# Last stage of a four-layer network: turns, logits and gates of a sequence placed elsewhere among the first two experts

## The chip, the cores and the metric

One core of one Trainium2 chip. The metric is device time in microseconds (us) of one execution; the median of the runs counts. Engines: TensorE (PE, its weight loads PEld), VectorE (DVE), ScalarE (ACT), GpSimd (POOL), SyncE (SP, which issues the DMAs).

## The reference, cut to what matters

Input x is (B = 4 sequences, T = 1024 rows, D = 128), fp32. Four layers follow each other, each as x + norm(layer(norm(x))). The change lies in the last one, a mixture of 16 experts of which each row takes 3:

```python
raw_gate = softmax(einsum('btd,de->bte', x, gate))           # 16 logits a row
_, topk_idx = top_k(raw_gate, 3)
gate_topk = mask * raw_gate                                  # the three largest, scaled to sum 1
gate_topk = gate_topk / max(sum(abs(gate_topk)), 1e-12)
hidden = relu(einsum('btd,edh->bteh', x, W1) + b1)           # 128 -> 256, each of 16 experts
expert_out = einsum('bteh,ehd->bted', hidden, W2) + b2       # 256 -> 128
return einsum('bte,bted->btd', gate_topk, expert_out)
```

All 16 experts are computed for all rows, and the gate of an expert that is not chosen is zero.

## The kernel before

Stages A, B and C are the first three layers; stage D (`stage_d`, from L2028) is the last one. Each engine has its own list of instructions, written out by hand, and works through it in order; semaphores tie the lists together. Stage C leaves x in X3 and its own results in Y, and has begun norms that stage D finishes.

Stage D keeps 32 blocks of 128 rows in on-chip memory, 8 to a sequence (NJ). Experts are taken two at a time (an inner index a of 0 or 1), and the rows in 8 groups of 512, two to a sequence, so that a pair of experts is 16 steps p. A step is `up` (4 matmuls into PH: both halves of the hidden layer), `relu` (ACT, two activations into HT), `down` (16 matmuls into PY) and `accumulate` (DVE, four operations that add the gated result to acc). HT, PY and the halves of PH are double-buffered: `up(p)` waits for relu(p-2), `relu(p)` for down(p-2), `down(p)` for relu(p) and accumulate(p-2). On PE, `down(p-1)` follows `up(p)`.

The first pair of experts is written out (`FIRST` orders its steps by sequence: steps 4b to 4b+3 belong to sequence b, first both groups of expert 0, then both of expert 1), the others run in a loop. Among the first pair stands what each sequence b needs once:

- norms: (4, b) is the norm of x ahead of this layer, (3, 3) the norm behind stage C for the last sequence. DVE `begin` (statistics), ACT `seeds`, DVE `end`, ACT `write` in two halves of four blocks. Norm (4, 3) needs POOL's addition to x (L2118), and this needs norm (3, 3) written.
- `turn_x(b)` (PE, L2147, two groups of four transposes) once the norm (4, b) is written; `x_copy(b)` (ACT, L2231) into xT; `logit(b)` (PE, L2154); `gate_max(b)` (DVE, L2350 and L2351); `gate_exp(b)` (ACT, L2248); `gates(b)` (DVE, L2356 to L2378, 31 operations that each wait for the one before).
- `turn_g(b)` (PE, L2162), `g_copy(b)` (ACT, L2237) into gT, `bias(b)` (PE, L2170: gates times b2), `b_copy(b)` (ACT, L2243), which gives acc its first value. `accumulate` of a sequence's first steps waits for it (`acc_ready`).

The results of `turn_x`, `logit`, `turn_g` and `bias` go to two banks in turn (PT, L2077), seven uses for a sequence; `bank_free` (L2126) makes a use wait until the use two ahead of it has been read.

PE's order of before (L2201 to L2212): turn_x(0) and logit(0) stand ahead; then, for each b, turn_x(b) and logit(b) (b > 0) ahead of step 4b; the steps 4b to 4b+3; and turn_g(b), bias(b) behind `up` of the last of them, step 4b+3. ACT's list (L2269 on) and DVE's (L2399 on) are written out to fit it. SP loads the weights of the second pair when the last `down` of the first pair that reads expert 0 (step 13) and expert 1 (step 15) is done.

Of the kernel before, what the change touches and what calls it, by code (L numbers as in the profile page):

```python
# [2022 lines left out]
def stage_d(nc, sem, X3, Y, identf, gate, W1, b1, W2, b2, order_dram, out_dram):  # L2023
# [13 lines left out]
    with ExitStack() as ctx:  # L2037
# [35 lines left out]
        block = ctx.enter_context(nc.Block())  # L2073


        USES = [(b, k) for b in range(B) for k in range(7)]
        bank = lambda b, k: PT[(7 * b + k) % 2]  # L2077
        xs, ys, accs = (lambda q: X3[:, q, :]), (lambda q: Y[:, q, :]), (lambda q: acc[:, q, :])

        ORDER = [(4, 1), (4, 2), (3, 3), (4, 3)]  # L2080
# [43 lines left out]
        @block.tensor  # L2124
        def _(pe):
            def bank_free(b, k):  # L2126

                n = 7 * b + k - 2
                if n < 0:
                    return  # L2130
                pb_, pk = USES[n]
                if pk < 2:
                    pe.wait_ge(xT_ready, 2 * pb_ + pk + 1)
                elif pk == 2:
                    pe.wait_ge(shifted, pb_ + 1)
                elif pk < 5:
                    pe.wait_ge(gT_ready, 2 * pb_ + pk - 2)
                else:
                    pe.wait_ge(acc_ready, 2 * pb_ + pk - 4)

            def turn_x(b):
                if b > 0:
                    pe.wait_ge(ln.written, ORDER.index((4, b)) + 1)
                for g in range(2):
                    bank_free(b, g)
                    for u in range(4):
                        ins = pe.transpose(bank(b, g)[:, u * P:(u + 1) * P], Y[:, b * NJ + 4 * g + u, :], identf[:, :])  # L2147
                    ins.then_inc(turned, 1)

            def logit(b):  # L2150
                pe.wait_ge(xT_ready, 2 * b + 2)
                for n in range(NJ):
                    t0 = (b * NJ + n) * P
                    ins = pe.matmul(bank(b, 2)[:, n * NE:(n + 1) * NE], xT[:, t0:t0 + P], wg[:, :], start=True, stop=True)  # L2154
                ins.then_inc(logits, 1)

            def turn_g(b):
                pe.wait_ge(g_ready, b + 1)
                for g in range(2):
                    bank_free(b, 3 + g)  # L2160
                    for u in range(4):
                        ins = pe.transpose(bank(b, 3 + g)[0:NE, u * P:(u + 1) * P], G[:, b * NJ + 4 * g + u, :], identf[:, :])  # L2162
                    ins.then_inc(g_turned, 1)

            def bias(b):
                for g in range(2):
                    pe.wait_ge(gT_ready, 2 * b + g + 1)
                    for u in range(4):
                        t0 = (b * NJ + 4 * g + u) * P
                        ins = pe.matmul(bank(b, 5 + g)[:, u * P:(u + 1) * P], gT[:, t0:t0 + P], b2r[:, :], start=True, stop=True)  # L2170
                    ins.then_inc(bias_mm, 1)


            def up(t2, w32, p, k=None):
                a, g = (p if k is None else k) // NG, (p if k is None else k) % NG
                if g == 0:
                    pe.wait_ge(w_in[a], w32)
                for c in range(NC):
                    pe.wait_ge(h_ready, t2 + 2 * p + c + 1)
                    pe.matmul(PH[2 * (p % 2) + c][:, :], w1[:, a, c * P:(c + 1) * P], xT[:, g * FG:(g + 1) * FG],  # L2180
                              start=True, stop=True).then_inc(up_mm, 1)

            def down(t, t2, p, k=None):
                a = (p if k is None else k) // NG
                pe.wait_ge(h_ready, t2 + 2 * p + 6)
                pe.wait_ge(added, t + p + NG - 1)
                for u in range(4):
                    for c in range(NC):
                        ins = pe.matmul(PY[p % 2][:, u * P:(u + 1) * P], HT[:, p % 2, c, u * P:(u + 1) * P], w2[:, a, c, :],  # L2189
                                        start=(c == 0), stop=(c == NC - 1))  # L2190
                ins.then_inc(down_mm, 1)

            pe.sem_inc(down_mm, NG + 1)
            turn_x(0)
            pe.wait_ge(c_in, 64)
            for c in range(NC):
                ins = pe.transpose(PH[0][:, c * NE:(c + 1) * NE], b1r[:, c * P:(c + 1) * P], identf[0:NE, 0:NE])
            ins.then_inc(b1_turned, 1)
            logit(0)
            pe.wait_ge(b1_ready, 1)  # L2200
            for b in range(B):  # L2201
                if b > 0:
                    turn_x(b)
                    logit(b)
                for p in range(4 * b, 4 * b + 4):
                    up(0, 32, p, FIRST[p])
                    if p == 4 * b + 3:
                        turn_g(b)
                        bias(b)
                    if p > 0:  # L2210
                        down(0, 0, p - 1, FIRST[p - 1])
            down(0, 0, EG - 1, FIRST[EG - 1])  # L2212

            with pe.Fori(1, NE // 2) as i:
                t, t2, w32 = pe.snap(i * EG), pe.snap(i * (2 * EG)), pe.snap(i * 32 + 32)
                up(t2, w32, 0)
                for k in range(EG):
                    if k + 1 < EG:
                        up(t2, w32, k + 1)
                    down(t, t2, k)  # L2220

        @block.scalar
        def _(act):
# [3 lines left out]
            def x_copy(b):  # L2227
                for g in range(2):
                    act.wait_ge(turned, 2 * b + g + 1)
                    t0 = (2 * b + g) * FG  # L2230
                    act.copy(xT[:, t0:t0 + FG], bank(b, g)[:, :]).then_inc(xT_ready, 1)  # L2231
# [13 lines left out]
            def gate_exp(b):  # L2245
                act.wait_ge(shifted, b + 1)
                r = slice(b * NJ, (b + 1) * NJ)
                act.activation(G[:, r, :], G[:, r, :], ACT.Exp).then_inc(gate_exped, 1)  # L2248
# [10 lines left out]
            def first(p):  # L2259
                relu(0, 0, 0, p, FIRST[p])  # L2260

            def seeds(n):
                ln.seeds(act, step, ORDER.index(n), n[1] * NJ, NJ)

            def write(n, h):
                ln.write(act, ORDER.index(n), xs if n[0] % 2 == 0 else ys, ys, n[1] * NJ, NJ, (h * NJ // 2, (h + 1) * NJ // 2))
# [8 lines left out]
            gate_exp(0)  # L2275
            first(0)
            write((4, 1), 0)
            first(1)
            write((4, 1), 1)
            first(2)  # L2280
            first(3)
            g_copy(0)
            b_copy(0)
            x_copy(1)
            seeds((4, 2))
            gate_exp(1)
            first(4)
            write((4, 2), 0)
            first(5)
            write((4, 2), 1)  # L2290
            seeds((3, 3))
            first(6)
            write((3, 3), 0)
            first(7)
            write((3, 3), 1)
            g_copy(1)
            b_copy(1)
            x_copy(2)
            gate_exp(2)
            seeds((4, 3))  # L2300
            first(8)
            write((4, 3), 0)
            first(9)
            write((4, 3), 1)
            first(10)
            first(11)
            g_copy(2)
            b_copy(2)
            x_copy(3)
            gate_exp(3)  # L2310
            for p in range(12, 16):
                first(p)
            g_copy(3)
            b_copy(3)
            with act.Fori(1, LASTI) as i:
                t, t2, e0 = act.snap(i * EG), act.snap(i * (2 * EG)), act.snap(i * 2)
                for k in range(EG):
                    relu(t, t2, e0, k)
# [14 lines left out]
        def _(dve):  # L2333
# [9 lines left out]
            def end(n):  # L2343
                ln.end(dve, step, ORDER.index(n), n[1] * NJ, NJ)
# [51 lines left out]
            def first(p):  # L2396
                accumulate(0, 0, p, FIRST[p])
# [3 lines left out]
            gate_max(0)  # L2401
            end((4, 1))
            gates(0)
            first(0)
            first(1)
            begin((4, 2))
            first(2)
            gate_max(1)
            end((4, 2))
            begin((3, 3))  # L2410
            first(3)
            gates(1)
            end((3, 3))
            for p in range(4, 7):
                first(p)
            begin((4, 3))
            gate_max(2)
            end((4, 3))
            first(7)
            gates(2)  # L2420
            for p in range(8, 11):
                first(p)
            gate_max(3)
            first(11)
            gates(3)
            for p in range(12, 16):
                first(p)
            with dve.Fori(1, LASTI) as i:
                t, e0 = dve.snap(i * EG), dve.snap(i * (2 * NBLK))
# [104 lines left out]
```

## Time and profile before

| | |
|---|---|
| median of 3 runs | 4348.81 us (4348.29 to 4357.59) |
| the profiled execution | 4360.05 us, span of its instructions 4358.0 us |
| mean granted PE clock | 0.935 of full |
| busy over the span | PE 3810.0 us (87%), DVE 3596.5 (83%), POOL 2885.4 (66%), ACT 2798.6 (64%) |
| stage D, from the first `turn_x` to the end | 3831.4 to 4358.0 us |
| its first pair of experts, steps 0 to 15 | 3838.4 to 3947.4 us |

Times in the rows are from the start of the span. A matmul on PE is pipelined, so a group's printed length overlaps the next by 0.1 to 0.2 us, and an idle time is from that end. fp32 matmuls are recorded as two passes (an up of two matmuls as x4, a down of eight as x16). The granted clock is the share of full speed that TensorE was given: 1.00 is 2.4 GHz and 0.50 is 1.2 GHz. "Waited for" names the instruction that ended an idle time.

### The profile page before, as it was taken

Reading aid. Unit: us, or ns where it says so; the run is one execution under the profiler, and the core shown is the slowest. Engines: PE = TensorE matmul, PEld = TensorE weight load, DVE = VectorE, ACT = ScalarE, POOL = GpSimd, SP = SyncE. Lnnn points to the kernel's source line nnn. Section 1 sums busy time; section 2 is a strip of 40 time slices with the busy share of each in tenths; the row PEclk is TensorE's granted clock in tenths of the full one; section 3 lists DMA queues with packets and bytes.
Section 4 is the critical chain, followed back from the end, with each engine's and each line's share of the span. In section 5 each row is a group of like instructions: output and inputs, shape, how many; then the busy total and the mean of one; then the engine's idle time right before and its main releaser. Section 6 shows DMA issues by size and latency. Waiting matters only on the chain. (4 is left out here: it accounts for less than half of the span.)

```text
span 4358.0 us, 106169 instructions
## 1 busy us (share of the span) xinstructions
PE 3810.0 (87%) x39573; PEld 2687.7 (62%) x39573; DVE 3596.5 (83%) x7969; ACT 2798.6 (64%) x5651; POOL 2885.4 (66%) x2913
## 2 busy tenths in 40 slices
PE   1002699999999999999999999999999998889998
PEld 1001377765777667775677756777477775667776
DVE  8989599988999889997999979999799986653334
ACT  2001588866888678885788858887588874543334
POOL 5955599966999479993999929998399970000000
PEclk7555799999999999999999999999999998989999
DMA  0010111111111111111111111111011110000000
GB/s 22 0 38 20 56 37 40 41 56 30 41 41 38 49 35 41 41 41 41 44 37 41 41 41 45 41 41 61 20 41 41 41 31 22 1 6 10 10 10 24
DMA packets 82229, 147.40 MB, mean 34 GB/s; under 512 B 30618, under 2 KB 54356, under 8 KB 79828
## 3 DMA queue, kind: packets, MB, share of 16 engines
q1 hardware_dynamic: 81748, 140.97, 11.0%
q8 instruction: 304, 4.98, 0.5%
q14 instruction: 177, 1.45, 0.1%
HBM read 33.91 MB, written 6.29 MB: 9 GB/s over the span
## 5 line engine op out<-in xcount | busy, mean ns | idle before, releaser
L794 POOL TENSOR_TENSOR b_qk<-b_qk,b_m 128x512 f32<-128x512 f32 x768 | 973.9, 1277 | 328.6 <-DVE b_m L1410 319.3
L801 POOL TENSOR_TENSOR b_qk<-b_qk,b_rn 128x512 f32<-128x512 f32 x768 | 776.6, 1042 | 79.4 <-DVE b_rn L1432 69.3
L887 PE MATMUL b_PQ<-b_wqkv,b_xst 128*128 128x512 f32 x1536 | 791.7, 598 | 37.8 <-POOL b_xst L789 23.6
L1407 DVE TENSOR_TENSOR b_qk<-b_PQ,b_tab 128x512 f32<-128x512 f32 x768 | 529.1, 689 | 111.9 <-ACT b_sq L1173 96.2
L1209 ACT COPY b_PTz<-b_PT 64x512 f32<-64x512 f32 x768 | 443.8, 578 | 239.4 <-PE b_PT L929 234.7
L1173 ACT ACTIVATE b_sq<-b_PQ 128x512 f32<-128x512 f32 x768 | 459.9, 599 | 175.0 <-DVE b_ss L1415 117.5
L905 PEld LDWEIGHTS b_PT<-identf,b_qk 128*128 128x128 f32 x3072 | 370.3, 141 | 318.8 <-issue 293.5
L1410 DVE TENSOR_TENSOR b_m<-b_PQ,b_tab 128x512 f32<-128x512 f32 x768 | 523.1, 681 | 0.0
L1415 DVE TENSOR_REDUCE b_ss<-b_sq 128x8 f32<-128x512 f32 x768 | 503.4, 676 | 0.0
L905 PE MATMUL b_PT<-identf,b_qk 128*128 128x128 f32 x3072 | 472.8, 277 | 3.8 <-ACT b_qTz L1181 2.2
L1181 ACT COPY b_qTz<-b_PT 64x512 f32<-64x512 f32 x768 | 441.2, 574 | 16.2 <-PE b_PT L905 11.5
L817 POOL TENSOR_TENSOR b_Sm<-b_Sm,b_rinv 128x512 f32<-128x512 f32 x384 | 399.1, 1044 | 30.2 <-DVE b_rinv L1455 29.6
L811 POOL TENSOR_TENSOR b_Sm<-b_Sm,b_mx 128x512 f32<-128x512 f32 x384 | 399.6, 1042 | 23.3 <-DVE b_mx L1449 23.3
L893 PE MATMUL b_PQ<-b_wqkv,b_xst 128*128 128x512 f32 x768 | 399.7, 602 | 17.3 <-DVE b_m L1410 17.3
L917 PE MATMUL b_PS<-b_kT,b_qTz 128*64 128x64 f32 x12288 | 400.4, 223 | 0.3 <-ACT b_kT L1188 0.3
L948 PEld LDWEIGHTS b_PO<-b_PTz,b_VS 128*64 128x64 f32 x6144 | 313.4, 139 | 140.6 <-issue 137.9
L917 PEld LDWEIGHTS b_PS<-b_kT,b_qTz 128*64 128x64 f32 x12288 | 374.0, 138 | 32.6 <-issue 20.2
L2392 DVE SCALAR_TENSOR_TENSOR d_acc<-d_PY,d_GE,d_acc 128x128 f32<-128x128 f32 x512 | 144.0, 344 | 297.3 <-PE d_PY L2189 277.3
L948 PE MATMUL b_PO<-b_PTz,b_VS 128*64 128x64 f32 x6144 | 381.9, 226 | 1.2 <-ACT b_PTz L1209 1.2
L955 PE MATMUL b_PO<-b_OT,b_wo 128*128 128x128 f32 x3072 | 375.4, 275 | 1.1 <-ACT b_OT L1217 0.5
L948 PE MATMUL b_PO<-b_PTz,b_V 128*64 128x64 f32 x6144 | 372.1, 223 | 0.0
L955 PEld LDWEIGHTS b_PO<-b_OT,b_wo 128*128 128x128 f32 x3072 | 358.3, 192 | 6.7 <-ACT b_OT L1217 6.0
(284 smaller groups left out, 7229.8 us busy)
## 6 DMA issues: line engine op xcount, KB each, us to landing
b_VS<-b_V SPq DMA_DIRECT2D x192, 384.0 KB, 3.5
b_VS<-b_V SPq DMA_DIRECT2D x192, 128.0 KB, 3.4
b_wqkv<-in_L_ffn_Wqkv_dram SPq DMA_DIRECT2D x6, 1536.0 KB, 8.3
b_tab<-in_rot_dram SPq DMA_DIRECT2D x6, 1024.0 KB, 8.5
d_w<-in_L_ffn_W_dram SPq DMA_DIRECT2D x32, 128.0 KB, 2.1
b_wo<-in_L_ffn_Wo_dram SPq DMA_DIRECT2D x6, 512.0 KB, 4.1
a_X<-in_L_attn_x_dram SPq DMA_DIRECT2D x1, 2048.0 KB, 7.9
x<-a_V SPq DMA_DIRECT2D x1, 2048.0 KB, 6.3
```

The lines of the kernel that those rows point to most:

```text
L794: pool.tensor_tensor(x, x, m2[:, c % 2, :], ALU.add).then_inc(summed, 1)
L801: pool.tensor_tensor(x, x, rn[:, j % 2, 8 * c:8 * c + 8].unsqueeze(2).broadcast_to([P, 8, DH]), ALU.mult)\
L887: pe.matmul(PQ[c % 2][:, :], xst[:, j % 2, :], wqkv[:, c * 512:(c + 1) * 512], start=True, stop=True)\
L905: mm = pe.transpose(PT[g % 2][:, p * P:(p + 1) * P], qk[:, j % 2, (4 * g + p) * P:(4 * g + p + 1) * P], identf[:, :])
L917: mm = pe.matmul(PS[h][HALF * i:HALF * i + HALF, P * p + HALF * u:P * p + HALF * u + HALF], qTz[:, 4 * h + p, w, :, :].rearrange("p a t -> ...
L948: mm = pe.matmul(out[:, i], v, PTz[:, 4 * h + p, i, a, :, :].rearrange("p u t -> p (u t)"), start=True, stop=True)
L955: mm = pe.matmul(PO[0][:, 0:P], wo[:, p, :], OT[:, p, :], start=(p == 0), stop=(p == NP - 1))
L1173: act.activation(sq[:, c % 2, :], PQ[c % 2][:, :], ACT.Square).then_inc(squared, 1)
L1209: ins = act.copy(PTz[r, 4 * h:4 * h + 4, :, :, u, :].rearrange("p c i a t -> p (c i a) t"), PT[h][r, :].rearrange("p (c t) -> p c t", t=WIN))
L1407: dve.tensor_tensor(qk[:, j % 2, c * 512:(c + 1) * 512].rearrange("p (h d) -> p h d", d=DH), src, ctab, ALU.mult)
L1410: dve.tensor_tensor(m2[:, c % 2, :].rearrange("p (h a d) -> p h a d", a=2, d=DH // 2), swapped, stab, ALU.mult)\
L1415: dve.tensor_reduce(ss[:, 8 * c:8 * c + 8, 0], sq[:, c % 2, :].rearrange("p (h d) -> p h d", d=DH), AX.X, ALU.add)\
```

## The change

The rows of sequence b+1 are turned behind `up` of step 4b+1 and its logits formed behind `up` of step 4b+2, each ahead of the `down` that follows. The gates of a sequence b > 0 are turned, and its bias formed, behind `up` of its first step 4b in place of its last; those of sequence 0 stay behind step 3. The bank of a use is found by its place in PE's new order, and logit and bias ask `bank_free` too. ACT's and DVE's lists are put in an order that fits. No instruction of an engine is added or removed but these waits.

```diff
-        USES = [(b, k) for b in range(B) for k in range(7)]
-        bank = lambda b, k: PT[(7 * b + k) % 2]
+        ROWS, GATES = range(3), range(3, 7)
+        USES = [(0, k) for k in ROWS]
+        for b in range(B):
+            ahead = [(b + 1, k) for k in ROWS if b + 1 < B]
+            USES += ahead + [(b, k) for k in GATES] if b == 0 else [(b, k) for k in GATES] + ahead
+        bank = lambda b, k: PT[USES.index((b, k)) % 2]
...
-                n = 7 * b + k - 2
+                n = USES.index((b, k)) - 2
...
             def logit(b):
                 pe.wait_ge(xT_ready, 2 * b + 2)
+                bank_free(b, 2)
...
+                        if u == 0:
+                            bank_free(b, 5 + g)
                         ins = pe.matmul(bank(b, 5 + g)[:, u * P:(u + 1) * P], gT[:, t0:t0 + P], b2r[:, :], start=True, stop=True)
...
             for b in range(B):
-                if b > 0:
-                    turn_x(b)
-                    logit(b)
                 for p in range(4 * b, 4 * b + 4):
                     up(0, 32, p, FIRST[p])
-                    if p == 4 * b + 3:
+                    if p == (3 if b == 0 else 4 * b):
                         turn_g(b)
                         bias(b)
+                    if p == 4 * b + 1 and b + 1 < B:
+                        turn_x(b + 1)
+                    if p == 4 * b + 2 and b + 1 < B:
+                        logit(b + 1)
                     if p > 0:
                         down(0, 0, p - 1, FIRST[p - 1])
...
@@ ACT @@
             first(0)
             write((4, 1), 0)
+            write((4, 1), 1)
             first(1)
-            write((4, 1), 1)
+            x_copy(1)
             first(2)
+            seeds((4, 2))
+            gate_exp(1)
             first(3)
             g_copy(0)
             b_copy(0)
-            x_copy(1)
-            seeds((4, 2))
-            gate_exp(1)
+            write((4, 2), 0)
             first(4)
-            write((4, 2), 0)
+            write((4, 2), 1)
+            g_copy(1)
+            b_copy(1)
             first(5)
-            write((4, 2), 1)
+            x_copy(2)
             seeds((3, 3))
             first(6)
             write((3, 3), 0)
+            gate_exp(2)
             first(7)
             write((3, 3), 1)
-            g_copy(1)
-            b_copy(1)
-            x_copy(2)
-            gate_exp(2)
-            seeds((4, 3))
             first(8)
-            write((4, 3), 0)
-            first(9)
-            write((4, 3), 1)
-            first(10)
-            first(11)
             g_copy(2)
             b_copy(2)
+            seeds((4, 3))
+            write((4, 3), 0)
+            write((4, 3), 1)
+            first(9)
             x_copy(3)
+            first(10)
             gate_exp(3)
-            for p in range(12, 16):
-                first(p)
+            first(11)
+            first(12)
             g_copy(3)
             b_copy(3)
+            for p in range(13, 16):
+                first(p)
@@ DVE @@
             gates(0)
+            begin((4, 2))
+            gate_max(1)
+            end((4, 2))
             first(0)
             first(1)
-            begin((4, 2))
+            gates(1)
             first(2)
-            gate_max(1)
-            end((4, 2))
+            first(3)
             begin((3, 3))
-            first(3)
-            gates(1)
+            first(4)
+            first(5)
             end((3, 3))
-            for p in range(4, 7):
-                first(p)
+            gate_max(2)
+            gates(2)
+            first(6)
+            first(7)
             begin((4, 3))
-            gate_max(2)
             end((4, 3))
-            first(7)
-            gates(2)
-            for p in range(8, 11):
-                first(p)
+            first(8)
+            first(9)
             gate_max(3)
-            first(11)
+            first(10)
             gates(3)
-            for p in range(12, 16):
+            for p in range(11, 16):
                 first(p)
```

## Rows read from the trace of the kernel before

**Rows 1.** Windows: length; busy (count) PE, PEld, DVE, ACT, POOL; clock, DMA share, GB/s

```profile
3838.40:3947.40 109.00, 92.91 (x490) 70.15 (x491) 60.98 (x259) 48.42 (x99) 2.34 (x1) 0.84 0.01 3
3947.40:4003.50 56.10, 56.10 (x322) 40.80 (x321) 18.02 (x64) 21.99 (x32) 0.00 (x0) 1.00 0.04 11
```

**Rows 2.** Waits of PE, 3838 to 3948: us in total, times, longest

```profile
PE d_PT L2170 <- ACT d_gT L2237: 5.5, 4, 4.6
PE d_PT L2162 <- DVEq L2379: 5.2, 3, 1.7
PE d_PY L2189 <- DVE d_acc L2392: 3.3, 4, 1.0
PE d_PT L2154 <- ACT d_xT L2231: 2.1, 3, 0.7
```

**Rows 3.** Timeline of PE: start, us, line, count; idle before and its end

```profile
3838.40 5.97 PE L2180 MATMUL d_PH<-d_xT,d_w 128*128 128x512 f32 x8
...
3852.69 2.05 PE L2170 MATMUL d_PT<-d_b2r,d_gT 16*128 16x128 f32 x16 [0.45 <-ACT d_gT L2237]
3855.77 2.94 PE L2189 MATMUL d_PY<-d_w,d_HT 128*128 128x128 f32 x16 [1.04 <-DVE d_acc L2392]
...
3884.30 3.77 PE L2170 MATMUL d_PT<-d_b2r,d_gT 16*128 16x128 f32 x16 [4.56 <-ACT d_gT L2237]
3888.29 3.75 PE L2189 MATMUL d_PY<-d_w,d_HT 128*128 128x128 f32 x16 [0.22 <-DVE d_acc L2392]
...
3910.45 1.04 PE L2162 MATMUL d_PT<-identf,d_G 128*16 128x128 f32 x8 [1.74 <-DVEq L2379]
...
3925.29 1.95 PE L2189 MATMUL d_PY<-d_w,d_HT 128*128 128x128 f32 x16
...
3950.74 1.95 PE L2189 MATMUL d_PY<-d_w,d_HT 128*128 128x128 f32 x16
3952.52 1.88 PE L2180 MATMUL d_PH<-d_xT,d_w 128*128 128x512 f32 x4
3954.24 1.95 PE L2189 MATMUL d_PY<-d_w,d_HT 128*128 128x128 f32 x16
```

**Rows 4.** Windows of three of the seven stretches at the lower clock

```profile
3838.40:3843.00 4.60, 4.60 (x7) 2.02 (x8) 3.84 (x17) 1.72 (x4) 0.00 (x0) 0.50 0.00 0
...
3880.70:3894.10 13.40, 9.23 (x40) 8.57 (x40) 4.20 (x17) 6.09 (x14) 2.34 (x1) 0.50 0.00 1
...
3942.00:3945.40 3.40, 3.35 (x16) 3.38 (x17) 0.94 (x4) 0.00 (x0) 0.00 (x0) 0.50 0.00 0
```

**Rows 5.** Timeline of DVE

```profile
3839.91 0.28 DVE L2356 TENSOR_REDUCE d_gs<-d_G 128x8 f32<-128x128 f32 x1 [0.15 <-DVE d_ln_nmr L1716]
...
3848.85 0.27 DVE L2378 COPY d_GE<-d_G 128x128 f32<-128x128 f32 x1
3854.50 2.16 DVE L2392 SCALAR_TENSOR_TENSOR d_acc<-d_PY,d_GE,d_acc 128x128 f32<-128x128 f32 x8 [5.38 <-ACT d_acc L2243]
3856.58 1.64 DVE L1692 BATCH_NORM_STATS2 d_ln_st<-X 128x6 f32<-128x128 f32 x8
...
3859.01 1.13 DVE L2392 SCALAR_TENSOR_TENSOR d_acc<-d_PY,d_GE,d_acc 128x128 f32<-128x128 f32 x4
...
3878.73 0.17 DVE L1713 TENSOR_TENSOR d_ln_xy<-d_ln_var,d_ln_sq 128x8 f32<-128x8 f32 x1
...
3927.34 1.13 DVE L2392 SCALAR_TENSOR_TENSOR d_acc<-d_PY,d_GE,d_acc 128x128 f32<-128x128 f32 x4 [4.45 <-PE d_PY L2189]
```

**Rows 6.** Timeline of ACT

```profile
3842.86 1.64 ACT L1725 ACTIVATE Y<-X,d_ln_nmr,d_ln_rstd 128x128 f32<-128x128 f32 x4
...
3872.19 0.20 ACT L1704 ACTIVATE d_ln_log<-d_ln_var 128x8 f32<-128x8 f32 x1
...
3879.46 1.65 ACT L1725 ACTIVATE Y<-Y,d_ln_nmr,d_ln_rstd 128x128 f32<-128x128 f32 x4 [5.20 <-DVEq L1717]
...
3897.07 0.31 ACT L2248 ACTIVATE d_G<-d_G 128x128 f32<-128x128 f32 x1 [2.70 <-DVE d_G L2351]
```

## The prediction, made before the result was known

> **What bounds the kernel now.** I read the page first: one core, TensorE (PE) busy for most of the span, and the slices show the last stage (D) as its last eighth, with PE near full there. The diff touches nothing ahead of stage D, and in stage D only the first pair of experts. So the question is what PE does in that stretch, and the windows answer it. Sixteen groups of a later pair of experts take 56.10 us, PE busy all the time at full clock; the first pair takes 109.00 us, with PE busy for 92.91 and idle for 16.09 [rows 1]. The waits of PE give the idle time by cause: 5.5 for the copied gates (gT), 5.2 for the DVE's gates, 3.3 for the accumulators, 2.1 for the copied rows, 16.1 together [rows 2]. The clock tells the rest. There are seven stretches with a granted clock of 0.50 (1.2 of 2.4 GHz). The first holds 4.60 us of busy PE, the one after the 4.56 us wait 9.23, the last 3.35, and the seven together 30.48 [rows 4]. Half of that, 15.2 us, is what the lower level costs. So the first pair is 92.91 - 15.24 = 77.7 us of work at full clock, of which the experts are 56.1 and turns, logits and bias 21.6, and 16.1 + 15.2 = 31.3 us of loss. The change takes away no instruction of an engine; it can only move this loss, and 31.3 us (0.72%) is all that it could win.
>
> **What ends last in that stretch.** For each sequence b there is one long chain beside PE: logits, largest logit (DVE), exponential (ACT), gates (DVE), turn of the gates (PE), copy (ACT), bias (PE), copy to the accumulator (ACT), and only then may DVE accumulate. Gates(b) is 31 small DVE operations one behind the other, from 3839.91 to the end of the copy at 3848.85 + 0.27: 9.21 us, with about 0.1 to hand over to PE [rows 5]. An expert group on PE is an up and a down, 1.78 + 1.72 = 3.50 us [rows 3]. Before, DVE starts gates(b) at the end of an accumulate whose down is followed by five pieces (up, down, up, down, up: 3 x 1.72 + 2 x 1.78 = 8.7 us) before turn_g. That is why PE waits only 1.7 us there [rows 2, 3]. So I count for each station of the new order how much PE work stands between what lets gates start and turn_g.
>
> **The change, station by station** (work at full clock; a number without a group is from the rows just named).
>
> *Start, turn_x(1).* PE now does up 0, up 1, then turn_x(1), which needs the whole of norm (4,1) written. ACT writes its two halves one behind the other from 3842.86: 1.54 + 1.64 us [rows 6], so to 3846.1 with the handover. The two ups end at 3838.40 + 5.97 = 3844.4 [rows 3]. PE idles 1.8 us, new. The first halved stretch (2.3 us lost) stays.
>
> *logit(1), turn_g(0), bias(0).* x_copy(1) has a down and an up of PE (3.5 us) to hide two copies, so the wait for copied rows (2.1 us over three sequences) is gone; without that cover it would cost the 0.7 again. The two banks are now used in the order of PE's list. The new wait of logit is for a copy that it waits for anyway, and the bias's is the wait that it has. The second half of turn_g(0) now also waits for the largest logit of b = 1, which DVE finds right after logit(1), one down and one up earlier: hidden by about 3 us. Behind turn_g(0) the list is as before: 0.45 for gT and 1.04 for the accumulator, 1.5 us [rows 3].
>
> *turn_g(1).* DVE's list now has first(0), first(1), gates(1). First(0) cannot start before bias(0) is copied, though DVE stands idle ahead of it (5.38 us before, with ready norm work behind it in the list) [rows 5]. From its start: two accumulates 2.16, gates 9.21, handover 0.1: 11.4 us. PE in that time: down 2 from +1.27 (3854.50 to 3855.77) and up 4, to +4.9 [rows 3, 5]. PE idles 6.5 us; behind it the copy of the gates 0.3. Behind turn_g(1) in PE's list stand bias(1), down 3 and all the rest, so nothing fills the wait.
>
> *turn_g(2).* DVE: first(5), end of norm (3,3), gate_max(2), gates(2). Counted from the start of down 5: accumulate 5 begins at +2.05 (3925.29 to 3927.34) and takes 1.08; the norm's end 0.73 (3878.73 to 3879.46). Now ACT has half a write, 1.55, ahead of the exponential, 0.31 [rows 5, 6]. That is longer than gate_max (two operations of 0.29), so gates start at +5.7 and are through at +15.0. PE: down 5, up 7, down 6, up 8 = 7.0, with the end of the last matmul 7.2. PE idles 7.9 us, then 0.3. POOL's sum of x for sequence 3 is hidden in this wait.
>
> *turn_x(3).* Norm (4,3) begins behind first(7), which needs down 7, and down 7 stands behind turn_g(2) and bias(2). From the end of down 7: 0.1, accumulate 1.08, begin 2.43 (3856.58 to 3859.01), three seed activations of 0.2 with their steps 0.75, end 0.73, both halves written 3.2: 8.3 us [rows 5, 6]. PE has up 9 alone, 1.7. It idles 6.6 us, a wait that the kernel before does not have.
>
> *turn_g(3).* DVE: first(10), gates(3). From the end of down 10: 0.1 + 1.08 + 9.21 + 0.1 = 10.5; PE has up 12 alone, 1.7. It idles 8.75, then 0.3.
>
> Idle after: 1.8 + 1.5 + 6.5 + 0.3 + 7.9 + 0.3 + 6.6 + 8.75 + 0.3 = 34.0 us, against 16.1: **+17.9**.
>
> *Clock.* The 4.56 us wait was followed by 13.4 us at the lower level, with bias at 3.77 instead of 2.05 and the next down at 3.75 instead of 1.95; short waits of about 1 us were followed by 3.3 to 3.4 us of it, 1.7 lost [rows 3, 4]. The four long waits come out longer than 4.56 us, so I take a fall at each. The trace has no wait of 6 to 9 us; the bounds for each are 1.7 us (a short stretch) and 4.6 (half of 9.23). I take for the three turn_g 3.5 (0.5 of the turn, 1.72 of the bias, 1.3 of the down), nearer the 4.56 us row, and for turn_x(3) 2.4 (0.9 of the turn, 1.5 of the down). The 1.8 us wait at the start I count as 1.7, between 0 and 1.7. The halved stretch after bias(0) falls into the wait for gates(1). After: 2.3 + 1.7 + 3 x 3.5 + 2.4 = 16.9, against 15.2: **+1.7**.
>
> The Trainium skill says the same from its side (Perfetto Trace Analysis, section Matmul Optimizations): the engine's power follows its utilization, so matmuls should run back to back. The row of the 13.4 us stretch agrees. By that the sum is the one above; if the clock stayed up behind the waits it would be that of the second rival below.
>
> SP's loads of the second pair wait for down 13 and down 15, as before, and move along with them. The loop behind and the end of the kernel are untouched.
>
> **Sum:** 17.9 + 1.7 = +19.6 us. The profiled execution took 4360.05 us (span 4358.0 and 2.05 around it) and would become 4379.7. It is 11.2 us above the median of the runs, 4348.81; the stretch in question has no part in that which I can see, so the median becomes **4368 us**, 0.45% slower.
>
> **Rivals.**
>
> *The gates come off the path: faster.* Rows and logits are ready about half a sequence earlier, so gates(b) could be through before PE comes to turn_g(b). For it: after logit(1) DVE has nothing but begin, gate_max and end to do, and sat idle 5.38 us at that place. Then the three waits of turn_g (6.5 + 7.9 + 8.75) and their clock (10.5) go, turn_x(3) stays: 19.6 - 33.6 = -14.0, 4335 us. It decides by one point: DVE's next gates would have to start before the accumulates that stand ahead of them, at the latest some 9.3 us before PE reaches turn_g. Against it: the list puts gates(1) behind first(1), gates(2) behind first(5) and gates(3) behind first(10), and DVE did not pass a waiting accumulate when a norm stood behind it whose input stage C had left [rows 5]. The Trainium skill speaks for this one (Perfetto Trace Analysis, section Optimization Strategy: stretches with different busiest engines may gain from being interleaved); the trace shows that the DVE part was interleaved with PE before, with more cover. Chance 5%.
>
> *About the same.* PE waits as I count, but the lower clock costs nothing behind the four long waits, or the first wait shows none. Then loss is 34.0 + 2.3 = 36.3 against 31.3: +5.0, 4354 us. Against it: all seven halved stretches lie at such waits. Chance 9%.
>
> *More of the same.* Each long wait is followed by a stretch as costly as the longest of before: 2.3 + 1.7 + 4 x 4.6 = 22.4 instead of 16.9, +25.1, 4374 us; with longer handovers more. Within the range, but 6% for beyond it.
>
> **How the numbers follow.** Forecast, waits of 30 to 38 us with the clock between its bounds: 2.3 + 0 + 4 x 1.7 = 9.1 gives +11.8 and the upper bounds +25.1; the idle sum may be off by 2 us, and the medians by some 2 more: 4356 to 4378, chance 80%. A measurement of this kernel can tell about 0.2%, 8.7 us, from no change. Faster is the first rival, 0.05; within 0.2% the second and the edge of the forecast, 0.10; slower the rest, 0.85. The range leaves out the first rival, half of the second and what lies beyond.
>
> **What would show it.** In the profile of the changed kernel, the first pair should take about 128 us instead of 109; PE's waits for DVE at L2162 (its new number) should be three of 6 to 9 us instead of 1.7; a wait of about 6.6 us ahead of the turn of the last sequence's rows, ended by ACT's norm, should be new, and one of about 1.8 for sequence 1; the waits of the logits for copied rows should be gone. The clock should be 0.50 behind each long wait. I am wrong if DVE shows gates(b) ahead of the accumulates, if PE fills the waits, or if the first pair takes less than 109 us.

## The result: slower, and what the profile after shows

The changed kernel takes 4378.15 us (median of 6 runs, 4372.39 to 4380.87) against 4355.16 us for the kernel before in 6 runs: a ratio of 1.0054, 95% interval 1.0041 to 1.0067. The profiled execution has a span of 4374.9 us, 16.9 more than that of before. I count the first pair of experts from the start of its first `up` to the start of the loop's first `up`: 3838.40 to 3947.30 before, 108.9 us; 3834.04 to 3964.13 after, 130.1 us. So it is 21.2 us longer, and the rest of the span is 4.3 us shorter (4249.1 and 4244.8). That difference lies ahead of stage D, whose first `up` starts 4.4 us earlier here; the change touches nothing there.

Windows of the changed kernel (columns as in [rows 1]): the first pair whole, a later pair, then the five stretches with the lower clock and the longest one without.

```profile
3834.04:3964.13 130.09, 94.52 (x489) 72.01 (x490) 63.31 (x259) 48.51 (x99) 2.34 (x1) 0.81 0.01 3
3964.20:4020.30 56.10, 56.10 (x322) 40.80 (x322) 18.03 (x64) 21.99 (x32) 0.00 (x0) 1.00 0.03 11
3834.04:3836.80 2.76, 2.76 (x5) 1.21 (x6) 2.16 (x11) 0.90 (x2) 0.00 (x0) 0.50 0.00 0
3837.00:3863.90 26.90, 18.63 (x113) 13.24 (x111) 19.29 (x82) 16.09 (x35) 0.00 (x0) 1.00 0.00 1
3864.30:3874.30 10.00, 8.52 (x38) 7.42 (x39) 2.34 (x9) 2.32 (x4) 0.00 (x0) 0.50 0.01 2
3895.00:3908.50 13.50, 8.81 (x39) 7.71 (x40) 5.26 (x20) 2.32 (x4) 0.00 (x0) 0.50 0.01 2
3915.40:3922.20 6.80, 4.99 (x24) 4.99 (x25) 0.00 (x0) 4.08 (x9) 0.00 (x0) 0.50 0.00 0
3935.90:3952.70 16.80, 11.00 (x43) 8.83 (x44) 6.24 (x23) 2.32 (x4) 0.00 (x0) 0.50 0.00 1
```

A later pair still takes 56.10 us, as in [rows 1]. In the first one PE is busy 94.5 us and idle 35.6, against 16.1. The stretches at a clock of 0.50 hold 36.1 us of busy PE (2.76 + 8.52 + 8.81 + 4.99 + 11.00). Half of that, 18.0 us, is what the lower clock costs by the forecast's measure, against 15.2 before; there is no fall between 3837 and 3864.

Waits of PE there, which answer [rows 2]:

```profile
PE d_PT L2168 <- DVEq L2389: 25.1, 3, 10.0
PE d_PT L2152 <- ACT Y L1725: 8.9, 2, 6.7
PE d_PY L2197 <- DVE d_acc L2402: 1.0, 1, 1.0
PE d_PT L2178 <- ACT d_gT L2246: 0.5, 1, 0.5
```

PE's timeline at those waits, which answers [rows 3]:

```profile
3841.32 1.10 PE L2152 MATMUL d_PT<-identf,Y 128*128 128x128 f32 x8 [2.22 <-ACT Y L1725]
...
3865.78 1.88 PE L2168 MATMUL d_PT<-identf,d_G 128*16 128x128 f32 x8 [6.36 <-DVEq L2389]
3867.58 3.78 PE L2178 MATMUL d_PT<-d_b2r,d_gT 16*128 16x128 f32 x16
3871.29 3.51 PE L2197 MATMUL d_PY<-d_w,d_HT 128*128 128x128 f32 x16
...
3899.69 1.88 PE L2168 MATMUL d_PT<-identf,d_G 128*16 128x128 f32 x8 [10.00 <-DVEq L2389]
...
3917.22 1.97 PE L2152 MATMUL d_PT<-identf,Y 128*128 128x128 f32 x8 [6.68 <-ACT Y L1725]
...
3941.70 1.87 PE L2168 MATMUL d_PT<-identf,d_G 128*16 128x128 f32 x8 [8.74 <-DVEq L2389]
3943.51 3.78 PE L2178 MATMUL d_PT<-d_b2r,d_gT 16*128 16x128 f32 x16
3947.22 3.78 PE L2197 MATMUL d_PY<-d_w,d_HT 128*128 128x128 f32 x16
```

Line 2168 is `turn_g` and line 2152 `turn_x` in the changed kernel. The gates end three waits of 25.1 us together, where it was three of 5.2. The waits for copied rows are gone. Two waits of `turn_x` for a written norm are new, 2.2 and 6.7 us. Behind each of the three waits for gates the turn takes 1.9 us (1.04 in [rows 3]) and the bias 3.78 (2.05). The new waits for a free bank are not what holds PE there: turn_g(2) starts at 3899.69, 0.11 us after the last copy of gates(2) below has ended.

One thing in DVE's timeline was not in my sum: in gates(2) a copy of 0.23 us takes 2.38, about as long as POOL's addition to x, which starts 0.04 us ahead of it.

```profile
3888.22 0.29 DVE L2366 TENSOR_REDUCE d_gs<-d_G 128x8 f32<-128x128 f32 x1 [1.21 <-ACT d_G L2257]
...
3890.66 0.29 DVE L2377 TENSOR_TENSOR d_hot<-d_hot,d_best 128x128 f32<-128x128 f32 x1
3890.99 2.38 DVE L2379 COPY d_chosen<-d_hot 128x128 f32<-128x128 f32 x1
...
3899.31 0.27 DVE L2388 COPY d_GE<-d_G 128x128 f32<-128x128 f32 x1
```

POOL's timeline of the same stretch:

```profile
3890.95 2.34 POOL L2123 TENSOR_TENSOR X<-X,Y 128x1024 f32<-128x1024 f32 x1 [78.24 <-ACT Y L1725]
```

### The profile page after: what moved, and what is told of

It is laid out like the page before. It is cut to its first block and busy times, and to the rows that moved or that the text cites. A ratio compares the mean times of both kernels' runs of the same rounds, so it can differ in the third digit from the quotient of the medians.

```text
span 4374.9 us, 106181 instructions
## 1 busy us (share of the span) xinstructions
PE 3807.5 (87%) x39573; PEld 2683.8 (61%) x39573; DVE 3603.4 (82%) x7969; ACT 2795.7 (64%) x5651; POOL 2885.3 (66%) x2913
## 3 DMA queue, kind: packets, MB, share of 16 engines
q1 hardware_dynamic: 81748, 140.97, 10.8%
## 5 line engine op out<-in xcount | busy, mean ns | idle before, releaser
L1181 ACT COPY b_qTz<-b_PT 64x512 f32<-64x512 f32 x768 | 441.3, 575 | 15.4 <-PE b_PT L905 10.8
L917 PEld LDWEIGHTS b_PS<-b_kT,b_qTz 128*64 128x64 f32 x12288 | 374.0, 138 | 32.3 <-ACT b_kT L1188 16.7
```

Of the source, the lines that this page charges most:

```text
L917: mm = pe.matmul(PS[h][HALF * i:HALF * i + HALF, P * p + HALF * u:P * p + HALF * u + HALF], qTz[:, 4 * h + p, w, :, :].rearrange("p a t -> ...
```

## The experiments

The first question was whether PE waits because of the place of the gates in DVE's list (the forecast's cause) or because of the early place of `turn_g` in PE's list, whatever DVE does, or because of the moved rows. The others measure the clock's part, the norm's wait and the 2.1 us at turn_g(2). "First pair" and "rest of the span" are from the profiled execution; the ratio is to runs of the kernel before on the same chip.

| kernel | first pair, us | rest of the span, us | ratio to before, 95% interval |
|---|---|---|---|
| before | 108.9 | 4249.1 | 1 |
| changed | 130.1 | 4244.8 | 1.0054 [1.0041, 1.0067] |
| e1_gates_first | 119.3 | 4245.3 | 1.0025 [1.0010, 1.0039] |
| e2_one_pick | 115.7 | 4244.7 | 1.0015 [1.0005, 1.0025] |
| e3_fill | 120.0 | 4244.3 | 1.0031 [1.0018, 1.0043] |
| e4_norm_early | 122.6 | 4245.8 | 1.0028 [1.0016, 1.0040] |
| e5_rows_only | 98.7 | 4247.3 | 0.9981 [0.9972, 0.9991] |
| e6_pieces | 84.7 | 4247.1 | 0.9945 [0.9932, 0.9959] |
| e7_no_copy | 131.2 | 4241.4 | one run, 4374.56 us |
| e8_pool_late | 129.2 | 4245.8 | 1.0047 [1.0033, 1.0061] |
| e9_pieces_earlier | 80.8 | 4245.0 | 0.9933 [0.9917, 0.9949] |

The rest of the span stays within 4241 to 4249 us in all of them, so what moves the time is the first pair.

### e1_gates_first: the gates ahead of the accumulates

```diff
 # DVE
-            first(0); first(1); gates(1)
+            gates(1); first(0); first(1)
-            first(5); end((3, 3)); gate_max(2); gates(2)
+            end((3, 3)); gate_max(2); gates(2); first(5)
-            first(9); gate_max(3); first(10); gates(3)
+            gate_max(3); gates(3); first(9); first(10)
 # ACT
-            write((3, 3), 0); gate_exp(2)
+            gate_exp(2); write((3, 3), 0)
```

> The changed kernel, with gates(1), gates(2) and gates(3) on DVE put ahead of the accumulates that stood before them (first(0) and first(1); first(5); first(9) and first(10)), and ACT's exponential for sequence 2 ahead of the write of norm (3, 3). PE's list is unchanged. If the place of the gates among DVE's accumulates is the cause, the waits of PE at turn_g go from 6.4 / 10.0 / 8.7 us to about 0 / 4 / 3.5, the wait for accumulate 0 ahead of down 2 grows from 1.0 to about 5, the first pair goes from 130 to 113-119 us and the kernel to about 4362-4367 us. If the early place of turn_g in PE's list is the cause whatever DVE does, the waits stay above 6 us and the time at 4375 or more.

Waits of PE in this kernel:

```profile
PE d_PT L2168 <- DVEq L2390: 8.6, 2, 5.4
PE d_PT L2152 <- ACT Y L1725: 7.7, 2, 6.3
PE d_PY L2197 <- DVE d_acc L2403: 5.0, 1, 5.0
PE d_PT L2178 <- ACT d_gT L2246: 2.6, 2, 2.1
```

The waits at turn_g went from 6.4 / 10.0 / 8.7 us to 0 / 5.4 / 3.3, the wait for accumulate 0 grew to 5.0, and the first pair came out 10.8 us shorter. Its 119.3 us, and the kernel's 4367.86, lie just above what the first theory gave (113 to 119 and 4362 to 4367). PE's list is the same, and at turn_g(1) the wait is gone; so the early place of turn_g costs because DVE comes to the gates late.

### e2_one_pick: shorter gates

```diff
-                for k in range(TOPK):
+                for k in range(1):
```

> The changed kernel with one pick in place of three in the gates of every sequence: 14 of the 31 DVE operations of gates(b) are left out (4.5 us by 0.32 each), so each row keeps its largest expert only. If the length of the gates chain lies wholly on PE's path, each of the three waits at turn_g falls by 4.5 us, to about 1.9 / 5.5 / 4.2, the clock behind them falls less often, and the first pair goes from 130 to 112-117 us (13.5 of idle time and up to 4 of the clock). If PE waits for something else there (a copy of ACT, a bank), the waits stay and the time with them.

Wait of PE in this kernel for the gates:

```profile
PE d_PT L2168 <- DVEq L2389: 10.6, 3, 5.7
```

The three waits were 0.4, 5.7 and 4.4 us, 14.5 less, and the first pair 14.4 shorter. The two left-out picks take 4.3 us in the changed kernel (gates(1): 3859.69 to 3863.98), somewhat less than the 4.5 that I gave. The waits at turn_g(2) and turn_g(3) fell by just that; at turn_g(1) it was 5.9, as the down and the `up` ahead of it ran some 1.6 us slower here (3.18 and 2.42 us against 2.02 and 1.88). So the left-out work lies on PE's path at its full length at all three places.

### e3_fill: PE kept busy in its waits

```diff
+            def fill(b, k, n):
+                bank_free(b, k)
+                for _ in range(n):
+                    pe.matmul(bank(b, k)[:, :], w1[:, 0, 0:P], xT[:, 0:FG], start=True, stop=True)
...
+                        fill(b, 3, (0, 7, 11, 10)[b])
                         turn_g(b)
...
+                        fill(b + 1, 0, (0, 0, 7)[b])
                         turn_x(b + 1)
```

> The changed kernel with matmuls that nobody reads put into PE's long waits, ahead of what it waits for: 7, 11 and 10 of 128x512 ahead of turn_g(1), turn_g(2) and turn_g(3), 7 ahead of turn_x(3), each 0.86 us at full clock, so somewhat less than each wait. If the lower clock behind the waits costs what the halved busy time says ((8.5 + 8.8 + 5.0 + 11.0) / 2 = 16.7 us), the granted clock stays at 1.00 there and the first pair goes from 130 to 114-118 us. If the lower clock is only a companion of the waits and costs nothing that PE would not have waited for anyway, the first pair stays within 3 us of 130.

PE's timeline in this kernel, at the turns of the gates and at the last turn of the rows:

```profile
3866.91 1.04 PE L2168 MATMUL d_PT<-identf,d_G 128*16 128x128 f32 x8
...
3897.16 1.04 PE L2168 MATMUL d_PT<-identf,d_G 128*16 128x128 f32 x8 [0.56 <-DVEq L2396]
3898.52 2.02 PE L2178 MATMUL d_PT<-d_b2r,d_gT 16*128 16x128 f32 x16 [0.32 <-ACT d_gT L2253]
3900.47 3.46 PE L2197 MATMUL d_PY<-d_w,d_HT 128*128 128x128 f32 x16
...
3912.33 1.09 PE L2152 MATMUL d_PT<-identf,Y 128*128 128x128 f32 x8 [0.44 <-ACT Y L1725]
...
3934.45 1.04 PE L2168 MATMUL d_PT<-identf,d_G 128*16 128x128 f32 x8
3935.81 2.02 PE L2178 MATMUL d_PT<-d_b2r,d_gT 16*128 16x128 f32 x16 [0.32 <-ACT d_gT L2253]
3937.76 3.23 PE L2197 MATMUL d_PY<-d_w,d_HT 128*128 128x128 f32 x16
```

(An `up` is two matmuls of this size and a `down` eight small ones, each recorded as two passes.) The first pair took 120.0 us, between the two expectations, so neither came out. At the turns and the biases behind the waits the clock was up (1.04 and 2.02 us). From turn_g(1) to the start of the loop the changed kernel takes 98.4 us and this one 86.7: 11.7 less, or 3.7, 2.4, 2.4 and 3.3 for the four stretches from one long wait to the next. Ahead of turn_g(1) 1.6 us are lost again, 1.1 of them because the filling ran past the end of gates(1).

So keeping PE busy gave back 11.7 of the 16.7 us that half of the busy time says. The rows show where most of the rest went. With the turn at full clock PE waits 0.32 us for the copied gates at three places, 1.0 together. And behind two of the biases the clock fell one step later: `down` and the next `up` took 3.46 and 2.15 us, and 3.23 and 2.40, against 1.95 and 1.88, which is 3.6 together (granted clock 0.55 from 3900.5 to 3903.9 and 0.60 from 3937.8 to 3940.9), although PE had been idle for under 1 us. With these, 16.2 of the 16.7 us are found. The run shows about 12 us as the price of the lower clock behind the long waits, and it does not speak against the larger figure.

### e4_norm_early: norm (4, 3) ahead of accumulates 6 and 7

```diff
 # DVE
-            first(6); first(7); begin((4, 3)); end((4, 3))
+            begin((4, 3)); end((4, 3)); first(6); first(7)
 # ACT
-            g_copy(2); b_copy(2); seeds((4, 3))
+            g_copy(2); seeds((4, 3)); b_copy(2)
```

> The changed kernel with norm (4, 3) begun and ended on DVE ahead of accumulates 6 and 7 in place of behind them, and ACT's seeds for it right behind the copy of the gates. If the wait of 6.7 us at turn_x(3) comes from the norm's place behind accumulate 7 (and so behind down 7, which stands behind turn_g(2) and bias(2)), it goes to under 1 us, the lower clock behind it goes too, and the first pair goes from 130 to 120-123 us. If it comes from POOL's addition or ACT's two writes, it stays above 3 us.

The two costliest waits of PE in this kernel:

```profile
PE d_PT L2168 <- DVEq L2390: 23.4, 3, 10.0
PE d_PT L2152 <- ACT Y L1725: 1.4, 1, 1.4
```

The one wait left at line 2152 is that of turn_x(1), 1.4 us; the 6.7 us one is gone, and the first pair is 7.5 us shorter. It was the place of the norm (4, 3) behind accumulate 7. The first pair is within the 120 to 123 us that I gave.

### e5_rows_only: the rows ahead, the gates turned late

```diff
-            USES += ahead + [(b, k) for k in GATES] if b == 0 else [(b, k) for k in GATES] + ahead
+            USES += ahead + [(b, k) for k in GATES]
...
-                    if p == (3 if b == 0 else 4 * b):
-                        turn_g(b)
-                        bias(b)
...
+                    if p == 4 * b + 3:
+                        turn_g(b)
+                        bias(b)
 # ACT: its list put in an order that fits (cut here)
 # DVE, from end((4, 2)) on
+            begin((3, 3)); first(0); first(1); end((3, 3)); first(2); first(3); gates(1); gate_max(2)
+            begin((4, 3)); first(4); first(5); end((4, 3)); first(6); first(7); gates(2); gate_max(3)
+            first(8); first(9); first(10); first(11); gates(3)
```

> One part of the change alone: rows of sequence b+1 are turned and its logits formed beside the experts of b, as in the changed kernel, but gates are turned and the bias formed behind the up of step 4b+3, as before, with gates(b) on DVE behind accumulate 4b-1 (b = 1, 2) or 11 (b = 3), and norm (3, 3) moved into DVE's idle time ahead of accumulate 0. If it is the second part (gates turned at the beginning) that costs, the waits at turn_g are about 0 / 0 / 1.7 us, those for the rows are gone, the first pair takes 92-98 us and the kernel gets 11-17 us faster than before. If moving the rows ahead is itself what costs (its DVE and ACT work collides with the experts of the sequence ahead), the first pair takes more than 109 us.

Waits of PE in this kernel:

```profile
PE d_PY L2197 <- DVE d_acc L2403: 3.0, 4, 1.0
PE d_PT L2178 <- ACT d_gT L2246: 2.7, 3, 1.9
PE d_PT L2168 <- DVEq L2390: 2.5, 2, 1.7
PE d_PT L2152 <- ACT Y L1725: 1.2, 1, 1.2
```

The first pair takes 98.7 us, 10.2 less than before, and the kernel is faster than before by 0.19% [0.09%, 0.28%], which is some 8 us and less than the 11 to 17 that I gave. The first pair is also just above my 92 to 98. The waits for gates are 0.8, 0 and 1.7 us; of those for the rows, turn_x(1) still waits 1.2. So turning the rows ahead of time does not cost, and it is the other part that turns the sign. That the rows by themselves gain is not shown. Norms (3, 3) and (4, 3) moved as well in this kernel, and the longest wait of before, 4.56 us for the copied gates [rows 3], is gone, behind which the clock had been down for 13.4 us [rows 4]; in ACT's list of before that copy stood behind the write of norm (3, 3).

### e6_pieces and e9_pieces_earlier: the gates cut up

Rows ahead, gates in four parts with accumulates between them, on PE a list written out (u is `up`, d `down`, x, l, g, b the turn of the rows, logit, turn of the gates, bias):

```diff
+ x0 l0 u0 u1 d0 u2 x1 d1 g0 u3 l1 b0 u4 d2 d3 x2 u5 l2 d4 u6 d5 g1 u7 b1 u8 d6
+ d7 x3 u9 l3 d8 u10 d9 g2 u11 b2 u12 d10 d11 u13 d12 u14 g3 d13 b3 u15 d14 d15
 # norm (3, 3) begun and ended ahead of gates(0), ACT's list put in an order that fits (cut here)
 # DVE, gates(b, part): 0 scale and first pick, 1 and 2 the next picks, 3 the end
+ gate_max(1) first(0) first(1) gates(1, 0) first(2) gates(1, 1) first(3) gates(1, 2) gate_max(2) gates(1, 3)
+ begin((4, 3)) end((4, 3)) first(4) first(5) gates(2, 0) first(6) gates(2, 1) first(7) gates(2, 2) gate_max(3) gates(2, 3)
 # e6
+ first(8) first(9) gates(3, 0) first(10) gates(3, 1) first(11) gates(3, 2) gates(3, 3)
 # e9
+ gates(3, 0) gates(3, 1) first(8) first(9) first(10) gates(3, 2) first(11) gates(3, 3)
```

> Rows ahead as in the changed kernel, and the gates hidden: gates(b+1) on DVE cut into four parts with the accumulates of sequence b between them, turn_g(b) behind down 4b+1 and bias(b) an up later, norm (3, 3) begun at the stage's start. If cover for the gates on DVE is all that is missing, every wait at turn_g and at the turned rows is under 1 us, the first pair takes 82-88 us against 109 before and 130 in the changed kernel, and the kernel gets 20-27 us faster than before, faster than both. If interleaving on DVE itself delays the accumulates (PE then waits for them at down), the first pair takes 95 us or more and it is no better than the variant with the rows alone (98.7).

Waits of PE in e6_pieces:

```profile
PE d_PT L2166 <- DVEq L2386: 2.5, 1, 2.5
```

The first pair takes 84.7 us, with one wait left, of 2.5 us at turn_g(3). The kernel is 22.9 us faster than before (4334.25 against 4357.14). Compared with e5_rows_only, the cut gates, the later place of turn_g and bias, and the early norm (3, 3) came together; what each is worth was not separated. DVE stood idle for 5.9 us ahead of accumulate 8 there, so the first parts of gates(3) went into it:

> The kernel e6_pieces with the first two parts of gates(3) on DVE moved into its idle 5.9 us ahead of accumulate 8. The one wait left there at turn_g, 2.5 us for gates(3), goes, and the clock behind it no longer falls: the first pair goes from 84.7 to 80-82 us, with 78 as the floor of the work, and the kernel is 23-29 us faster than before. If the parts now delay accumulates 8 and 9, a wait of PE at down 10 or 11 appears and the first pair stays at 84 or more.

Windows of e9_pieces_earlier, its first pair and a later one:

```profile
3834.24:3915.04 80.80, 80.80 (x489) 60.92 (x490) 58.13 (x242) 47.48 (x96) 2.35 (x1) 0.94 0.02 4
3915.04:3971.10 56.06, 56.06 (x323) 40.76 (x322) 18.04 (x64) 22.00 (x32) 0.00 (x0) 1.00 0.04 11
```

PE is busy for all of the 80.80 us, and no wait of PE is left in the stretch. The clock is not up in all of it: besides the start of the stage (0.54 from 3834.24 to 3840.60) it fell once more, in the `up` behind bias(0), 0.59 from 3853.2 to 3856.2, without any wait of PE ahead of it:

```profile
3853.18 3.25 PE L2186 MATMUL d_PH<-d_xT,d_w 128*128 128x512 f32 x4
```

The kernel takes 4327.65 us (median of 6 runs) against 4358.42 (13 runs), 0.67% faster than before [0.51%, 0.83%] and 1.2% below the changed one. That is 30.8 us, a little more than the 23 to 29 that I gave. It is the fastest of the study.

### e7_no_copy and e8_pool_late: POOL's addition in gates(2)

```diff
 # e7
-                        dve.tensor_copy(chosen[:, r, :], hot[:, r, :])
+                        dve.tensor_tensor(chosen[:, r, :], hot[:, r, :], hot[:, r, :], ALU.max)
 # e8, ACT
-            write((3, 3), 1); first(8); g_copy(2); b_copy(2)
+            first(8); g_copy(2); write((3, 3), 1); b_copy(2)
```

> The changed kernel with the DVE copy of the first pick (chosen <- hot, 0.23 us, 2.38 us where it met POOL's addition in sequence 2) written as a maximum of hot with itself. If the copy form is what POOL's addition holds up, the operation takes 0.29 us in gates(2), no other DVE operation inside POOL's 2.3 us grows by more than 0.3 us, and the wait at turn_g(2) goes from 10.0 to about 7.9 us, the 2.1 by which my sum was short. If any DVE operation that meets POOL's addition waits for it, another one takes about 2.4 us and the wait stays at 10.

The operation in DVE's timeline of e7_no_copy:

```profile
3889.30 2.45 DVE L2379 TENSOR_TENSOR d_chosen<-d_hot 128x128 f32<-128x128 f32 x1
```

POOL's addition in the same kernel:

```profile
3889.26 2.34 POOL L2123 TENSOR_TENSOR X<-X,Y 128x1024 f32<-128x1024 f32 x1 [80.02 <-ACT Y L1725]
```

The operation written as a maximum took 2.45 us, again until POOL's addition, begun 0.04 us ahead of it, was done, and the wait at turn_g(2) stayed, at 10.07. The form of the copy is not the cause.

> The changed kernel with the second half of the write of norm (3, 3) moved on ACT behind the copy of gates(2), so that POOL's addition to x, which waits for it, runs when DVE's gates(2) are done. If POOL's addition is what lengthens gates(2), no DVE operation of it takes over 0.4 us, and the wait at turn_g(2) goes from 10.0 to 7.8-8.0 us, as my sum had it; the wait at turn_x(3) stays at 6-7 us, and the first pair gets about 2 us shorter, below what the times can tell from 130. If the 2.1 us came from something else, the wait stays at 10.

The turn of the gates of sequence 2 in PE's timeline of e8_pool_late:

```profile
3899.82 1.87 PE L2168 MATMUL d_PT<-identf,d_G 128*16 128x128 f32 x8 [7.85 <-DVEq L2390]
```

POOL's addition in the same kernel:

```profile
3903.94 2.34 POOL L2123 TENSOR_TENSOR X<-X,Y 128x1024 f32<-128x1024 f32 x1 [90.16 <-ACT Y L1725]
```

With the addition moved behind gates(2), the wait is 7.85 us, where my sum had 7.9, and no operation of gates(2) takes over 0.3 us. That settles the 2.1 us. The first pair is 0.9 us shorter and not about 2; among else the `down` and `up` behind bias(1) ran longer at the lower clock in this execution (3.78 and 2.89 us against 3.51 and 1.88).

## Why the prediction was right or wrong, point by point

The direction, the cause and each station's place came out as forecast. The time did not: 4378.15 us is just above the range of 4356 to 4378, and 9.7 above the 4368.4 of the sum. Of these, 6.3 are the base and 3.4 the rise: 23.0 us between the medians, where I had 19.6. The interval of the ratio is a rise of 18 to 29 us, so it holds the 19.6. In the sum:

| step | predicted, us | measured, us |
|---|---|---|
| wait of turn_x(1) | 1.8 | 2.2 |
| gT and accumulator behind turn_g(0) | 1.5 | 1.6 |
| wait of turn_g(1) | 6.5 | 6.4 |
| wait of turn_g(2) | 7.9 | 10.0 |
| wait of turn_x(3) | 6.6 | 6.7 |
| wait of turn_g(3) | 8.75 | 8.7 |
| copied gates, three times 0.3 | 0.9 | 0 |
| idle, all | 34.0 | 35.6 |
| lost to the lower clock (half of the busy time) | 16.9 | 18.0 |
| the clock's part against before, as busy time of PE | +1.7 | +1.6 |
| first pair against before | +19.6 | +21.2 |

The 21.2 us are 19.5 of idle time and 1.6 of busy time; the other 0.1 is where the window of [rows 1] ends. The hit at turn_g(1) is partly luck: in e4_norm_early and e8_pool_late, with the same lists up to there, the clock was down in the `down` and `up` ahead of it, and the wait was 4.7 us. The turn started no later by that, 10.1 us behind the start of that `down` in each.

**The step that failed outside the stage: the base.** I put the sum on the median of the runs shown ("so the median becomes 4368 us"), 4348.81, and allowed 2 us for it. That was a median of three runs, 4348.29, 4348.81 and 4357.59, whose own spread is 9.3 us; with six runs the kernel before stands at 4355.16, and beside the experiments at 4353.86 (25 runs), 4357.14 (11) and 4358.42 (13). So the base was some 5 to 10 us low; all 55 runs of before lie between 4346.24 and 4361.08. The profiled execution, at 4360.05, was nearer to most of these medians, and I had noted its distance of 11.2 us and taken it off. From 4355.16 the same sum gives 4374.8, inside the range. The range had to reach over the spread of the runs shown. That 4378.15 came out 0.15 us beyond the range and not within it is chance, with the six runs after spread over 8.5 us; that the middle of the range lay too low is not.

**The step that failed inside it: "POOL's sum of x for sequence 3 is hidden in this wait".** It was hidden from PE's list, not from DVE, whose gates ended the wait. I looked for who waits for POOL and not for what it runs beside. In the kernel before it ran while DVE was idle (3883.86 to 3886.20, with DVE idle from 3879.4 to 3887.0), so no row of before showed the price: 2.1 us at turn_g(2), confirmed by e8_pool_late. POOL's addition in the kernel before:

```profile
3883.86 2.34 POOL L2118 TENSOR_TENSOR X<-X,Y 128x1024 f32<-128x1024 f32 x1 [65.95 <-ACT Y L1725]
```

DVE's first operation behind it:

```profile
3887.02 1.13 DVE L2392 SCALAR_TENSOR_TENSOR d_acc<-d_PY,d_GE,d_acc 128x128 f32<-128x128 f32 x4 [7.66 <-ACT d_acc L2243]
```

**The clock.** A fall behind each of the four long waits: right. Its size was not even: half of the busy time gives 4.3, 4.4, 2.5 and 5.5 us where I had 3.5, 3.5, 2.4 and 3.5; turn_g(3) lies above my upper bound of 4.6. The stretch at the stage's start cost 1.4 where I had 2.3, and the 1.7 us behind the wait of turn_x(1) did not come: the clock was 1.00 from 3837 on. So the total came near in part by errors that cancelled. Of the copied gates I counted 0.3 three times; behind a turn of 1.88 us the wait is nothing, behind one of 1.04 in e3_fill it is 0.32. e3_fill gave back 11.7 of the 16.7 us that half of the busy time says for the four long waits; 4.5 of the other 5.0 are in its rows, so the measure is not refuted, but only the 11.7 are shown.

**The rivals.** That the gates come off the path was false for this list, but e1_gates_first, e6_pieces and e9_pieces_earlier show that its condition is the right one: DVE has to start the gates ahead of the accumulates, or between them, and in the last two PE also turns them later. The rule of the Trainium skill that I set beside it (Perfetto Trace Analysis, section Optimization Strategy: interleave stretches with different busiest engines) holds in e9_pieces_earlier, 80.8 us, and not in the changed kernel, where the early turn of the gates took the cover away. "About the same" would have needed the clock to cost nothing, and e3_fill says about 12 us at least.

## What to carry to other kernels

Before a step is moved to an earlier place in one engine's list, count the work that will stand between the start of what it waits for and itself: here 3.5, 7.0 and 1.7 us of TensorE work to cover 9.2 us of gates, where there had been 8.7. A long chain on an engine with slack can be cut up and laid between the short operations that others wait for: with the rows still ahead, the first pair went from 21 us longer than before to 28 us shorter with the gates in four parts, turned later, and the norm (3, 3) begun early. And when a sum of a few tenths of a per cent is put on a median, look first at the spread of the runs behind it.

## What the runs showed of the hardware that I had not expected

A DVE operation that begins while POOL adds two tiles in on-chip memory can stand until POOL is done: 2.38 us for a copy of 0.23, 2.45 us for a maximum of two tiles, each of them begun 0.04 us behind POOL's start and ended 0.08 and 0.15 us behind its end. Two other forms were held as well. In e1_gates_first an operation with two tiles as input takes 2.43 us (0.28 elsewhere), begun 0.06 us behind POOL's start at 3888.17. In e5_rows_only one on a tile of 128x8 takes 1.88 (0.17), until POOL's addition from 3877.26 to 3879.63 is done; PE's wait of 0.8 us at turn_g(1) there ends right behind that chain, 1.7 us longer by it. The reduction just ahead of it, begun while POOL was adding, kept its 0.29:

```profile
3888.23 2.43 DVE L2383 SCALAR_TENSOR_TENSOR d_rest<-d_hot,d_rest 128x128 f32<-128x128 f32 x1
```

```profile
3877.45 0.29 DVE L2385 TENSOR_REDUCE d_gs<-d_G 128x8 f32<-128x128 f32 x1
3877.78 1.88 DVE L2386 TENSOR_SCALAR d_gs<-d_gs 128x8 f32<-128x8 f32 x1
```

Accumulates are not held up: in e6_pieces two of them (eight operations) take 2.16 us beside POOL's addition, as in [rows 5].

Two accumulates, eight operations, in DVE's timeline of e6_pieces:

```profile
3854.72 2.16 DVE L2399 SCALAR_TENSOR_TENSOR d_acc<-d_PY,d_GE,d_acc 128x128 f32<-128x128 f32 x8 [1.08 <-ACT d_acc L2245]
```

POOL's addition beside them:

```profile
3853.99 2.35 POOL L2121 TENSOR_TENSOR X<-X,Y 128x1024 f32<-128x1024 f32 x1 [37.95 <-ACT Y L1725]
```

The Trainium skill has this (SBUF — State Buffer, section "SBUF: two separate sides"): a port pair that DVE and GpSimd share is a lock held for a whole instruction, and on DVE's side it concerns operations in a two-port mode, or with two inputs in SBUF (the on-chip memory of X, Y and the gates) when GpSimd reads SBUF too. The rows agree: the maximum and the operation of e1_gates_first have two such inputs, the reduction has one, and the accumulate takes one of its tiles from PY, a bank that TensorE writes. Whether the copy and the operation on 128x8 ran in a two-port mode no trace here shows.
